# Attention scores as sixteen fp32 products in 32-row by 64-column tiles over four banks, with unsplit queries and keys

### Which function is being tuned?

```python
def xattn(q, k, v, Wc, bc):            # q = layernorm(x); k = v = ctx
    qh = q.reshape(b, s, 4, 4, 16).transpose(0, 2, 3, 1, 4)   # 4 groups x 4 heads x 16
    kh = k.reshape(b, s, 4, 16).transpose(0, 2, 1, 3)
    vh = v.reshape(b, s, 4, 16).transpose(0, 2, 1, 3)
    scores = einsum('bghsd,bgtd->bghst', qh, kh) * 16 ** -0.5
    out = einsum('bghst,bgtd->bghsd', softmax(scores), vh)
    return out.transpose(0, 3, 1, 2, 4).reshape(b, s, 256) @ Wc.T + bc

def ffn(h):                            # h = layernorm(x)
    top_val, top_idx = top_k(softmax(h @ gate_weight.T), 8)
    w_tg = per-group sums of top_val / sum(top_val)
    gate, up = split(einsum('th,goh->tgo', h, gate_up_proj[dominant]))
    return einsum('tg,tgh->th', w_tg, (silu(gate) * up) @ down_proj[dominant].T)

x = x + xattn(layernorm(x), ctx, ctx, Wc, bc)
x = x + ffn(layernorm(x))
```

### What was edited?

The queries and keys stay fp32 and are not split: the first layer norm writes them in the order in which they are transposed, two query transposes replace four, and one key transpose replaces two. The keys are brought out of PSUM twice, each time multiplied by a column of zeros and ones (`own`) that keeps every second block of 16 rows. The scores of a pair are sixteen fp32 products, each of 32 rows by 64 columns over 128 moving columns, written to four banks and signalled by one semaphore increment. The banks are now four that are addressed as one tensor (A: scores, then values in bank 0, query and key transposes in bank 1, down projection in bank 2), two (B) for transposes and the output projection, and two (U), which also take the transposes of the second layer norm. The order within a step changes with it: the first piece of the up projection comes directly behind the scores on TensorE, and VectorE does the first gate product before the low part of the first inner half, and the second gate product and the low part of the second inner half ahead of the probability sums. ScalarE evacuates the transposes of the second layer norm behind the last gate piece.

```diff
-        ident_r = sb("ident_r", [P, P], F32R)
+        own = sb("own", [P, 2])
...
-        xn1 = sb("xn1", [P, D])
-        XS = sb("XS", [P, 4, NG, 2, HD], F32R)
-        CS = sb("CS", [P, 2, NG, 2, HD], F32R)
-        QT = sb("QT", [P, 2, 2, 2, S], F32R)
-        KT = sb("KT", [P, 2, 2, NG, KEYS], F32R)
+        xn1 = sb("xn1", [P, 2, NG, 2 * HD])
+        CS = sb("CS", [P, NG, 2, HD])
+        QT = sb("QT", [P, 2, 2, S])
+        KT = sb("KT", [P, 2, 2, KEYS])
...
-        SB = [bank("SB0"), bank("SB1")]
-        T = [bank(f"T{n}") for n in range(3)]
+        A = stack.enter_context(nc.psum_tensor("A", [P, NG, 512], F32))
+        B = [bank("B0"), bank("B1")]
         U = [bank("U0"), bank("U1")]
-        PV = bank("PV")
...
             def q_both(p):
 
-                pe.wait_ge(xs_hi, p + 1)
-                pe.wait_ge(xs_lo, p + 1)
-                for c in range(4):
-                    mm = pe.transpose(T[2][:, c * P:(c + 1) * P].bitcast(F32R),
-                                      XS[:, c, :, :, :].rearrange("p g s d -> p (g s d)"), ident_r[:, :])
+                pe.wait_ge(xn1_ready, p + 1)
+                for hp in range(2):
+                    mm = pe.transpose(A[:, 1, hp * P:(hp + 1) * P], xn1[:, hp, :, :].rearrange("p g c -> p (g c)"),
+                                      ident[:, :])
                 mm.then_inc(q_t, 1)
 
             def k_both(p):
                 pe.wait_ge(cs_ready, p + 1)
-                for part in range(2):
-                    m = pe.transpose(T[1][:, part * P:(part + 1) * P].bitcast(F32R),
-                                     CS[:, part, :, :, :].rearrange("p g s d -> p (g s d)"), ident_r[:, :])
-                m.then_inc(k_t, 1)
-
-            def score_half(p, b):
-
-
-                o = SB[b][:, :].rearrange("p (g hp k) -> p hp g k", g=NG, hp=2)
+                pe.transpose(A[:, 1, 2 * P:3 * P], CS[:, :, :, :].rearrange("p g a d -> p (g a d)"),
+                             ident[:, :]).then_inc(k_t, 1)
+
+            def score_tiles(p):
+
+
                 for hp in range(2):
-                    for part in range(2):
-                        m = pe.matmul(o[:, hp, :, :], QT[:, b, hp, :, :].rearrange("p a t -> p (a t)"),
-                                      KT[:, part, b, :, :].rearrange("p g k -> p (g k)"), start=(part == 0), stop=(part == 1))
+                    for g in range(NG):
+                        rows = slice(32 * g, 32 * g + 32)
+                        for b in range(2):
+                            o = A[64 * b:64 * b + 64, g, hp * P:(hp + 1) * P].rearrange("p (a k) -> p a k", a=2)
+                            m = pe.matmul(o, QT[rows, hp, b, :], KT[rows, :, b, :], start=True, stop=True)
                 m.then_inc(scores, 1)
 
             def probs_t(p, b):
                 pe.wait_ge(probs, 2 * p + b + 1)
-                if b == 0 and (not isinstance(p, int) or p > 0):
+                if b == 1:
+                    pe.wait_ge(pt_ready, 2 * p + 1)
+                elif not isinstance(p, int) or p > 0:
                     pe.wait_ge(rt_ready, p)
-                tb = T[2 * b]
                 for g in range(NG):
-                    m = pe.transpose(tb[:, g * P:(g + 1) * P], PR[:, b, g * P:(g + 1) * P], ident[:, :])
+                    m = pe.transpose(B[0][:, g * P:(g + 1) * P], PR[:, b, g * P:(g + 1) * P], ident[:, :])
                 m.then_inc(p_t, 1)
 
-            def values(p, b):
-                pe.wait_ge(pt_ready, 2 * p + b + 1)
-                if b == 0:
-                    pe.wait_ge(v_in, 64 * p + 64)
-                    if first(p, 0):
-                        pe.wait_ge(prep_lo, NGU)
-                    if not isinstance(p, int) or p > 0:
-                        pe.wait_ge(x1_ready, p)
-                for g in range(NG):
-                    m = pe.matmul(PV[32 * g:32 * g + 32, b * P:(b + 1) * P], VB[:, b, g, :, :].rearrange("p h d -> p (h d)"),
-                                  PT[:, b, g * P:(g + 1) * P], start=True, stop=True)
+            def values(p):
+                pe.wait_ge(pt_ready, 2 * p + 2)
+                pe.wait_ge(v_in, 64 * p + 64)
+                for b in range(2):
+                    for g in range(NG):
+                        o = A[32 * g:32 * g + 32, 0, 0:D].rearrange("p (hp b t) -> p b hp t", hp=2, b=2)[:, b, :, :]
+                        m = pe.matmul(o, VB[:, b, g, :, :].rearrange("p h d -> p (h d)"), PT[:, g // 2, g % 2, :, b, :],
+                                      start=True, stop=True)
                 m.then_inc(pv_done, 1)
 
...
                 if v is not None:
                     probs_t(v, 0)
                 if s is not None:
-                    pe.wait_ge(qt_ready, s + 1)
                     pe.wait_ge(kt_ready, s + 1)
-                    score_half(s, 0)
+                    if not isinstance(s, int) or s > 0:
+                        pe.wait_ge(sub_ready, 2 * s)
                     if not isinstance(s, int) or s >= 5:
                         pe.wait_ge(final, s - 4)
-                    score_half(s, 1)
+                    score_tiles(s)
                 prepare(prep[0])
-                if d is not None:
+                if u is not None:
+                    up_piece(u, 0)
+                if d is not None:
+                    if m is not None:
+                        pe.wait_ge(x1_ready, m + 1)
                     inner_t(d, 0)
                 if v is not None:
-                    if u is not None:
-                        pe.wait_ge(x2_lo, u + 1)
                     probs_t(v, 1)
-                if u is not None:
-                    up_piece(u, 0)
                 if u is not None:
                     up_piece(u, 1)
                 if d is not None:
                     inner_t(d, 1)
                 if v is not None:
                     pe.wait_ge(rb_ready, v + 1)
-                    pe.wait_ge(pt_ready, 2 * v + 1)
-                    for b in range(2):
-                        mm = pe.transpose(T[0][:, b * P:(b + 1) * P], RB[:, b, :, :].rearrange("p h d -> p (h d)"), ident[:, :])
+                    pe.wait_ge(pt_ready, 2 * v + 2)
+                    for hp in range(2):
+                        mm = pe.transpose(B[0][:, hp * P:(hp + 1) * P], RB[:, hp, :, :].rearrange("p h d -> p (h d)"), ident[:, :])
                     mm.then_inc(r_t, 1)
-                    values(v, 0)
-                    values(v, 1)
+                if s is not None:
+                    pe.wait_ge(sub_ready, 2 * s + 1)
+                if v is not None:
+                    values(v)
                 prepare(prep[1])
                 if nxt is not None:
                     q_both(nxt)
+                    k_both(nxt)
...
                     pe.wait_ge(xn2_ready, m + 1)
-                    if nxt is not None:
-                        pe.wait_ge(qt_ready, nxt + 1)
+                    if u is not None:
+                        pe.wait_ge(au_ready, 4 * u + 3)
+                    if first(m, 0):
+                        pe.wait_ge(prep_lo, NU)
                     for k in range(KC):
-                        mm = pe.transpose(T[2][:, k * P:(k + 1) * P], xn2[:, k * P:(k + 1) * P], ident[:, :])
+                        mm = pe.transpose(U[0][:, k * P:(k + 1) * P], xn2[:, k * P:(k + 1) * P], ident[:, :])
                     mm.then_inc(x2_t, 1)
                 if v is not None:
                     pe.wait_ge(on_ready, v + 1)
                     if first(v, 0):
-                        pe.wait_ge(prep_lo, 2)
-                    acc = PV[:, 0:D]
+                        pe.wait_ge(prep_lo, NGU)
+                    if d is not None:
+                        pe.wait_ge(a_lo, 2 * d + 2)
+                    acc = B[1][:, 0:D]
...
-            def xs_part_hi(p):
-                act.wait_ge(xn1_ready, p + 1)
-                act.activation(XS[:, :, :, 0, :].rearrange("p h g d -> p g h d"),
-                               xn1[:, :].rearrange("p (g h d) -> p g h d", g=NG, h=4), ACT.Copy).then_inc(xs_hi, 1)
-
             def q_evac(p):
-                act.wait_ge(q_t, p + 1)
-                for b in range(2):
-                    m = act.activation(QT[:, b, :, :, :].rearrange("p hp a t -> p a hp t"),
-                                       T[2][:, :].rearrange("p (a hp b t) -> p b a hp t", a=2, hp=2, b=2)[:, b, :, :, :], ACT.Copy)
-                m.then_inc(qt_ready, 1)
+                act.wait_ge(k_t, p + 1)
+                act.activation(QT[:, :, :, :].rearrange("p hp b t -> p (hp b t)"), A[:, 1, 0:D], ACT.Copy).then_inc(qt_ready, 1)
 
             def k_evac(p):
-                act.wait_ge(k_t, p + 1)
-                for g in range(NG):
-                    rows = slice(32 * g, 32 * g + 32)
-                    m = act.activation(KT[rows, :, :, g, :].rearrange("p s b k -> p (s b) k"),
-                                       T[1][rows, 0:2 * P].rearrange("p (a k) -> p a k", k=KEYS), ACT.Copy)
+
+                for a in range(2):
```

(128 more changed lines are left out.)

39 lines of the change are left out of this document (13 added, 26 removed).

### What did one profiled run look like?

One profiled execution on the slowest core, in us unless ns is written; L12 is line 12 of the kernel. 1 busy time (PEld: TensorE's weight loads), 2 busy tenths in 40 slices (PEclk: granted clock), 3 DMA queues, 4 the chain that ended last, 5 costly groups with the idle time before them and its releaser, 6 DMA issues.

```text
span 420.7 us, 11448 instructions
## 1 busy us (share of the span) xinstructions
PE 391.2 (93%) x3058; PEld 360.1 (86%) x3058; DVE 345.3 (82%) x1140; ACT 281.6 (67%) x786; POOL 264.4 (63%) x402
## 2 busy tenths in 40 slices
PE   0577999999999999999999999999999999999995
PEld 0466989989989989899889999998899899999994
DVE  3787898888888988888889888888889888887662
ACT  3566667766777677767777777667776777665431
POOL 4424476777666676776666767766666767755453
PEclk9888899999999999999999999999999999999998
DMA  8711011111111111111111111111111100111000
GB/s 190 161 24 34 13 21 33 31 34 34 34 22 20 33 33 31 33 34 34 34 19 22 34 31 31 34 34 34 20 21 34 32 18 20 20 20 21 13 14 25
DMA packets 54867, 14.56 MB, mean 35 GB/s; under 512 B 44962, under 2 KB 54850, under 8 KB 54850
## 3 DMA queue, kind: packets, MB, share of 16 engines
q1 hardware_dynamic: 52130, 13.65, 15.1%
q10 hardware_dynamic: 2720, 0.71, 0.8%
HBM read 10.14 MB, written 4.19 MB: 34 GB/s over the span
## 4 chain that ended last, share of the span: by engine, by line
PE 41%; DVE 34%; issue 14%; ACT 3%; DVEq 3%; POOL 2%; ACTq 1%; POOLq 0%
DVE SM L664 7%; PE PV L511 7%; DVE st L629 5%; PE SB L413 5%; PE U L395 5%; PE U L397 4%; DVE pden L669 4%; PE U L396 4%; PE SB L414 3%; PE SB L415 3%; DVE AT_lo L689 3%; DVE xn L739 2%; DVE AU L683 2%; PE SB L359 2%; DVE mx L658 2%
## 5 line engine op out<-in xcount | busy, mean ns | idle before, releaser
L395 PE MATMUL U<-WU_hi,X_hi 128*128 128x384 f32 (+1 forms) x256 | 91.8, 359 | 0.0
L397 PE MATMUL U<-WU_hi,X_lo 128*128 128x384 f32 (+1 forms) x256 | 87.3, 341 | 0.0
L396 PE MATMUL U<-WU_lo,X_hi 128*128 128x384 f32 (+1 forms) x256 | 86.9, 339 | 0.0
L818 POOL TENSOR_TENSOR rs<-ag,half 128x1 f32<-128x1 f32 x64 | 35.2, 551 | 74.4 <-DVE ag L636 74.4
L855 POOL TENSOR_TENSOR GW<-GT,WG 128x384 f32<-128x384 f32 x64 | 52.9, 826 | 31.2 <-DVE WG L783 29.7
L859 POOL TENSOR_TENSOR AW<-AU,GW 128x384 f32<-128x384 f32 x64 | 64.4, 1007 | 6.2
L549 ACT ACTIVATE KT<-T 32x256 fp32r<-32x256 f32 x128 | 48.0, 375 | 28.5 <-PE T L349 27.4
L563 ACT ACTIVATE GT<-U 128x192 f32<-128x192 f32 x128 | 41.7, 326 | 31.9 <-PE U L397 29.0
L413 PE MATMUL SB<-DN_hi,AT_hi 128*128 128x256 f32 x192 | 59.8, 311 | 3.5 <-DVE AT_lo L689 1.2
L414 PE MATMUL SB<-DN_lo,AT_hi 128*128 128x256 f32 x192 | 54.3, 283 | 0.0
L415 PE MATMUL SB<-DN_hi,AT_lo 128*128 128x256 f32 x192 | 54.2, 282 | 0.0
(11 more groups left out here) (86 smaller groups left out, 995.1 us busy)
## 6 DMA issues: line engine op xcount, KB each, us to landing
out<-X SPq DMA_DIRECT2D x32, 128.0 KB, 1.7
X<-in_x SPq DMA_DIRECT2D x28, 128.0 KB, 2.1
VB<-in_ctx SPq DMA_DIRECT2D x128, 16.0 KB, 2.1
GU_raw<-in_L_ffn_gate_up_proj SPq DMA_DIRECT2D x8, 192.0 KB, 4.4
CTX<-in_ctx SPq DMA_DIRECT2D x28, 32.0 KB, 1.9
DN_raw<-in_L_ffn_down_proj SPq DMA_DIRECT2D x8, 96.0 KB, 2.6
X<-in_x ACTq DMA_DIRECT2D x1, 256.0 KB, 2.9
WC_raw<-in_L_xattn_Wc ACTq DMA_DIRECT2D x4, 64.0 KB, 4.4
```

What stands on the lines that cost most here:

```text
L395: pe.matmul(o, X2_hi[:, k, :], WU_hi[:, k, cols], start=(k == 0), stop=False)
L396: pe.matmul(o, X2_hi[:, k, :], WU_lo[:, k, cols], start=False, stop=False)
L397: m = pe.matmul(o, X2_lo[:, k, :], WU_hi[:, k, cols], start=False, stop=(k == KC - 1))
```

### What were the times without the change?

| | |
|---|---|
| median of three runs | 422.02 us (421.26 to 422.88) |
| profiled execution, its own time | 422.48 us |
| span of its records | 420.7 us |
| mean granted TensorE clock | 0.979 |
| TensorE matmul busy (PE) | 391.2 us, 93% |
| VectorE busy (DVE) | 345.3 us, 82% |
| ScalarE busy (ACT) | 281.6 us, 67% |
| GpSimd busy (POOL) | 264.4 us, 63% |
| chain that ended last, shares | PE 41%, DVE 34%, issue 14%, ACT 3%, DVE sequencer 3% |

### What was expected?

TensorE was taken to fill the 11.93 us step; 0.35 + 0.47 - 0.4 gave about 0.4 us, taken as 0.3 us over 32 steps, 9.6 us, plus about 1 us at the start: 411 us, range 399 to 424.

### What happened to the run time?

The edit cost 0.91% of the run time.

The kernel takes 425.51 us (median of 8 runs, 424.19 to 426.50), beside 421.38 us (8 runs) for the kernel before: a ratio of 1.0091, with a 95% interval of 1.0071 to 1.0110. It is slower by 0.9%, and the forecast was 411 us.

The account below looks back on a forecast made before the run.

Parts of the forecast that it names:

- TensorE fills the step before: TensorE fills the 11.93 us step almost fully; its only visible wait is 0.47 us before the down projection's second half.
- The row tiles overlap: Scores on TensorE: 32-row tiles overlap like the value products, so twice the records take about the old 1.20 us or less.
- the strongest way to a slower kernel: Only the two column tiles overlap, scores take about 1.8 us, the maximum waits for all: about 436 us; slower had 0.16.
- the sum: TensorE's gains and loss per step, 0.35 + 0.47 - 0.4, about 0.4 us; 0.3 us taken for 32 steps.
- 0.35 us less at queries and keys: On TensorE, halved query transposes and one of two key transposes gone save about 0.35 us a step.
- 0.47 us at the down projection: The earlier second-half AT_lo removes TensorE's 0.47 us wait before the second half of the down projection.
- 0.4 us more at the inner transposes: First-half AT_lo comes later on VectorE, so TensorE waits about 0.4 us before the second inner transposes.
- the shared banks as "something": New waits on shared banks cost something, so 0.3 us a step is taken off where the terms gave about 0.4 us.
- it does not set the end: GpSimd loses about 1.2 us of work a step and does not set the end.
- VectorE's 1.18 us of waiting: VectorE waits 1.18 us before X_lo, so a step can hardly go below about 10.7 us, whatever TensorE saves.

### Why was the prediction wrong?

**What decided the outcome.** The forecast was 411 us, and the kernel took 425.51 us, 0.9% more than before. The main cause is a ring of dependencies that two parts of the change close together. The transposes of the second layer norm were moved into bank U0, so TensorE may make them only when VectorE has read its third gate product out of that bank; and the output projection and the residual add, from which VectorE's next step follows, come behind them. VectorE's work from one residual add to that gate product therefore sets the step. In the same change the low part of the second inner half left the place in which it covered GpSimd's expert selection, so that this ring also holds 0.53 us of VectorE's waiting. The step became 12.05 us instead of 11.93 us; over the 28 steps that hold both scores and a down projection that is 3.4 us, which is also what the stretch from the first low part of an inner half (AT_lo) to the last grew by in the two traces (359.4 to 362.8 us), of the 4.1 us between the medians. With a bank of their own for these transposes and everything else as changed, the kernel took 411.71 us; with the low part of the second inner half put back and the bank still shared it took 415.41 us. The kernel before, with only the second gate product and this low part moved forward, took 412.09 us, and with the shared bank as well 426.83 us.

**TensorE fills the step before: right, but not the bound that mattered.** Before, TensorE waited visibly only 0.47 us of a step of 11.93 us, in front of the second half of the down projection. With the second gate product and the low part moved forward that wait is gone, the kernel before takes 412.09 us, and its chain of waits in a step is TensorE's.

**The row tiles overlap: right in kind, and the size was missed.** The prediction took about the old 1.20 us of eight fp32r products for the scores, or a little less; sixteen fp32 products of 32 by 64 took 0.69 us. So the strongest way to a slower kernel that was named, scores of 1.8 us and 436 us in all, did not come; the kernel became slower by another way. (Nor were the 436 us worked out: 0.6 us more for the scores, 0.4 us less by the sum and 0.1 us for shared banks make 0.3 us a step, about 432 us, and the waiting of the maximum had no price.) Matmul records overlap in any case, so their length of 280 ns says little. But full-array products of 256 columns start 0.12 us apart in the same trace; by that rate 32 records of 128 columns (two for a product) would take an estimated 1.9 us one behind the other, and they took 0.69 us. The Trainium skill, TensorEngine Tiling (Array Packing), section Key Properties, says that different tiles can load weights and multiply in parallel, and that a change of the tiling mode drains the engine. The trace agrees with the first by these 0.69 us, and is in line with the second by 0.16 us of idle time in front of the first tile.

**0.35 us less at queries and keys, 0.47 us at the down projection, 0.4 us more at the inner transposes: about right as terms, on a path that no longer set the end.** By the starts of the weight loads the query and key transposes went from 0.54 to 0.28 us, 0.26 us less. The wait at the down projection went. The wait at the second inner transposes came, 0.56 us at the weight loads and 0.26 us at the matmuls, for the forecast 0.4 us. These terms belong to a ring through TensorE that stands behind the one above. In the trace with the separate bank it goes 4.18 us through VectorE, from the residual add to the end of the first low part, 0.14 us to the second inner transposes, 5.83 us through TensorE to the transposes of the second layer norm, and 1.40 us to the next residual add. That is 11.55 us, the measured step, and the time was 411.71 us, beside the forecast of 411 us. This nearness is in part luck: the sum counted nothing for the scores, which saved half a microsecond a step and brought nothing, and it counted 32 steps where 28 are full. Moving the first low part forward, which halved the forecast wait, gave 426.93 us, no gain; making the query and key transposes twice gave 423.94 us, no loss.

**The step that failed: the shared banks as "something".** The prediction took 0.1 us a step for all new waits on shared banks. In the kernel after, the sharing of U0 alone cost 0.50 us a step (12.05 us with it, 11.55 us without it). The new wait for the third gate product was in the diff, and it could have been priced by rows of the kernel before:

```profile
206.50 0.35 DVE L683 SCALAR_TENSOR_TENSOR AU<-TH,U 128x192 f32<-128x192 f32 x1
...
207.30 0.38 PE L503 MATMUL T<-ident,xn 128*128 128x128 f32 x2
...
208.70 0.41 DVE L796 TENSOR_TENSOR X<-X,PV 128x256 f32 x1
```

There VectorE needed 10.08 us from the residual add (208.70 us) to the end of that product (206.85 us, and one step of 11.93 us later), and from the start of the transposes to the next residual add it was 1.40 us. Together that is below 11.93 us, and sharing looks free. It had to be added to the other edit: the low part moved out of GpSimd's shadow adds 0.53 us to the 10.08 us, and 10.6 + 1.4 is 12.0 us before any hand-over between the engines, more than the old step. Neither edit looks dear by itself. The price of the sharing was 13.8 us in the kernel after (425.51 against 411.71 us) and 14.7 us in the kernel before with the move (426.83 against 412.09 us). The sharing alone on the kernel before was not tried; that it would be free there is argued from these lengths, not shown.

The same holds for GpSimd, of which the prediction said that it does not set the end. Its expert selection takes 0.82 us, and took 0.80 us before, and its share of the chain that ended last went from 2% to 10%. In the kernel before with the move alone VectorE waits for it just as long, 0.52 us, and that costs nothing visible: there it lies in no ring that sets the step.

**VectorE's 1.18 us of waiting: a bound that held, and was of no use.** The prediction read from this wait, in front of the low part of the second layer norm's transposes (X_lo), that a step could hardly go below about 10.7 us. No run came near it. After the change VectorE waits about as long in all (0.53 us for GpSimd's expert selection, 0.61 us in front of X_lo), the first within VectorE's stretch of the ring and the second while the ring goes through TensorE. Slack is of use only if it can be moved.

**Why the wait is needed.** The transposes write columns 0 to 255 of U0, and the third gate product reads columns 192 to 383, so without the wait they would overwrite values that are still to be read. The Trainium skill, PSUM — Partial Sum Buffer, section PSUM bank collisions raise a hardware error, says that TensorE may not write to a bank while another engine reads it in the same 32 partitions, even at other columns, and that semaphores have to keep them apart, most simply by bank. No run here shows such a collision. By this rule other columns of U0 would not have done away with the wait; another bank did, and TensorE's wait of 0.59 us behind the gate product went with it.

**What the scores themselves are worth.** The kernel before with the move alone took 412.09 us, and the kernel after with the separate bank 411.71 us. These two differ in the scores, the unsplit queries and keys, the other shared banks and the order of the up projection, and the time is about the same. So the half microsecond that TensorE saves a step in the scores has not shown up in the time in any run; the second kernel still waits about 0.5 us a step at the second inner transposes, for the first low part, and the scores lie outside the ring of 11.55 us.

### What carries over to other kernels?

A buffer or bank that two stages share is an edge between engines: price it as a ring, from its reader on one engine round through everything that follows back to that reader one step later, and compare the sum with the present step, with all edits of the diff put in together. Work moved out from behind another engine's round trip leaves a wait where it stood; ask which ring that wait then lies in. When less work on the busiest engine is paid for with such an edge, look in the new kernel for where that engine now waits before a saving is counted.

### What did the runs show of the hardware?

Sixteen fp32 products of 32 rows by 64 columns over 128 moving columns, in four banks, took 0.69 us from the first to the end of the last, weight loads 0.45 us, while one record of them lasted 280 ns on average; their number is twice that of the value products (0.64 us for eight, on four column tiles), and their time nearly the same. That they would come out at little more than half of the 1.20 us before was not expected.
